# Four weight matrices of the last stage: split at the place of use instead of in the scores stage; the bias of the output projection computed as rows

**Profiler page.** The page is one execution under the profiler, slowest core; times in us unless marked ns, Lnnn a source line. Parts: engine busy times, 40 slices in busy tenths (PEclk is TensorE's granted clock), DMA queues, the critical chain, the costliest instruction groups (busy, mean ns, idle before and its releaser), DMA issues.

```text
span 2982.7 us, 38389 instructions
## 1 busy us (share of the span) xinstructions
PE 2945.2 (99%) x14480; PEld 2483.0 (83%) x14480; DVE 1587.5 (53%) x1976; ACT 1139.0 (38%) x1562; POOL 186.9 (6%) x273
## 2 busy tenths in 40 slices
PE   8999999999999999999999999999999999999997
PEld 7888888888888888888888888898999988888786
DVE  4337354342334734434257666674565542999993
ACT  3235222532223522253223222233333334566684
POOL 4000001001000000100110000001101110000000
PEclk9999999999999999999999999999999999999999
DMA  5222244354322324446395243254555547676511
GB/s 172 98 86 99 98 136 142 131 198 148 120 98 85 101 97 141 146 133 194 139 251 174 57 103 82 57 142 139 144 145 143 155 141 251 227 246 224 214 38 15
DMA packets 270240, 410.87 MB, mean 138 GB/s; under 512 B 19632, under 2 KB 200144, under 8 KB 268960
## 3 DMA queue, kind: packets, MB, share of 16 engines
q1 hardware_dynamic: 242336, 324.59, 35.2%
q0 software_dynamic: 25424, 84.33, 8.6%
q10 hardware_dynamic: 2352, 0.17, 0.1%
HBM read 314.64 MB, written 94.38 MB: 137 GB/s over the span
## 4 chain that ended last, share of the span: by engine, by line
PE 90%; DVE 6%; ACT 1%; issue 1%; DMA 1%; SPq 0%; POOL 0%; DVEq 0%; ACTq 0%; POOLq 0%
PE acc L416 24%; PE acc L418 24%; PE acc L417 24%; PE stat L416 4%; PE stat L417 4%; PE stat L418 4%; PE stat L645 3%; DVE u L2337 1%; DVE sq L2307 1%; DVE u L2295 1%; DVE sq L2315 0%; DVE n L2332 0%; DVE x L172 0%; DMA pre<-in_x_units 0%; PE stat L964 0%
## 5 line engine op out<-in xcount | busy, mean ns | idle before, releaser
L172 DVE TENSOR_TENSOR ws<-raw,ws 128x1024 fp32r<-128x1024 f32 x270 | 320.0, 1222 | 741.2 <-ACT ws L167 741.0
L167 ACT CAST ws<-raw 128x1024 fp32r<-128x1024 f32 x272 | 274.0, 1052 | 819.8 <-PE acc L418 759.0
L416 PE MATMUL acc<-x,ws 128*128 128x512 f32 x1152 | 449.9, 391 | 9.4 <-DVE x L322 9.4
L417 PE MATMUL acc<-x,ws 128*128 128x512 f32 x1152 | 448.9, 390 | 0.0
L418 PE MATMUL acc<-x,ws 128*128 128x512 f32 x1152 | 448.7, 389 | 0.0
L416 PE MATMUL acc<-h,ws 128*128 128x512 f32 x1024 | 399.2, 390 | 0.0
L418 PE MATMUL acc<-h,ws 128*128 128x512 f32 x1024 | 398.4, 389 | 0.0
L417 PE MATMUL acc<-h,ws 128*128 128x512 f32 x1024 | 398.3, 389 | 0.0
L416 PEld LDWEIGHTS acc<-x,ws 128*128 128x128 f32 x1152 | 216.6, 188 | 55.2 <-issue 9.3
L417 PEld LDWEIGHTS acc<-x,ws 128*128 128x128 f32 x1152 | 216.7, 188 | 45.5 <-issue 0.5
L418 PEld LDWEIGHTS acc<-x,ws 128*128 128x128 f32 x1152 | 216.6, 188 | 45.1
(11 more groups left out here) (203 smaller groups left out, 4836.0 us busy)
## 6 DMA issues: line engine op xcount, KB each, us to landing
raw<-in_w_units SPq DMA_DIRECT2D x272, 512.0 KB, 4.1
h<-s_scr SPq DMA_DIRECT2D x256, 256.0 KB, 5.2
s_scr<-tmp POOLq DMA_DIRECT2D x128, 256.0 KB, 3.9
h<-a_scr SPq DMA_DIRECT2D x64, 512.0 KB, 6.2
a_scr<-raw POOLq DMA_DIRECT2D x48, 512.0 KB, 4.9
raw<-in_late_units SPq DMA_DIRECT2D x43, 512.0 KB, 5.7
ri_scr<-stage SPq DMA_DIRECT2D x32, 512.0 KB, 7.1
ri<-ri_scr SPq DMA_DIRECT2D x16, 1024.0 KB, 6.3
```

What stands on the lines that cost most here:

```text
L167: nc.scalar.copy(dst[0], m.raw[:, k, :]).then_inc(s.hi_done, 1)
L172: nc.vector.tensor_tensor(dst[1], m.raw[:, k, :], dst[0].bitcast(F32), ALU.subtract).then_inc(s.lo_done, 1)
L416: nc.tensor.matmul(out, stationary[0], moving[0], start=start, stop=False)
L417: nc.tensor.matmul(out, stationary[0], moving[1], start=False, stop=False)
```

**Timings so far.**

- time, median of three: 2985.68 us (2985.39 to 2987.49)
- the profiled execution: 2984.34 us
- its span in the trace: 2982.7 us
- TensorE busy: 2945.2 us, 99%
- VectorE busy: 1587.5 us, 53%
- ScalarE busy: 1139.0 us, 38%
- GpSimd busy: 186.9 us, 6%
- granted TensorE clock, mean: 0.995

**Task.**

```python
sr, si = enc(x; er_*), enc(x; ei_*)              # two 2048-wide encoders, (B, N, D)
q, k, v = projections of sr and si                # real and imaginary
w = softmax(|q k*| / sqrt(HD))
attn_r = (w vr) @ Wo_r.T + bo_r                   # with vr = sr @ Wv_r.T + bv_r
attn_i = (w vi) @ Wo_i.T + bo_i                   # so bv enters as bv @ Wo.T + bo
R, I = attn_r, attn_i through int_Wr, int_Wi      # one pair of matrices for each n
f = cos(phase between states) * strength
sup = sum f * (R, I)
mr = sup_r @ meas_Mr.T - sup_i @ meas_Mi.T ; mi = sup_r @ meas_Mi.T + sup_i @ meas_Mr.T
amp = sqrt(mr**2 + mi**2)                         # sup normalised by its norm
z = gelu(layernorm(amp @ post_W.T + post_b))
h1 = relu(concat(z, x) @ W_top1 + b_top1)         # z's part is 512 x 512, x's part comes from an earlier stage
h2 = relu(h1 @ W_top2 + b_top2) ; y = h2 @ W_top3
```

**Patch.** The splitting in the scores stage is gone, with its scratch memory. The four matrices come raw into the last stage, in the same two buffers as the others, and both engines cut them there: 8 cuts more on each. The rows of constants (`load_rows`) are loaded behind the last cut. The orders of the last stage on every engine are new. The bias is made as two rows of 512 (16 matmuls with `bv` as stationary), copied to SBUF by ScalarE, and turned into columns by 8 small matmuls. Tiles 5 and 7 of x's part have a buffer of their own.

```diff
--- before.py
+++ after.py
 def qk_scalar / qk_vector: step
-        if isinstance(i, int) and i == 0:
-            split_hi(nc, act, m, s, k)          # VectorE: split_lo; GpSimd: split_pool
 def load_matrix(sp, io, m, s, index):
-    if index == 0:
-        sp.wait_ge(s.split_stored, 2 * SPLIT * 32)
 def values_tensor
-    def project_bias():
+    def bias_rows():
         pe.wait_ge(s.lo_done, 2 * (LATE_PAIR + 4))
         pe.wait_ge(s.bv_done, 2)
-        for e in range(2 * C):
-            ri, ec = divmod(e, C)
+        pe.wait_ge(s.wt_lo, 2)
+        for ri in range(2):
             for j in range(PAIRS):
                 for part in range(2):
-                    last = nc.tensor.matmul(m.stat[:, 3, 2 * e:2 * e + 2], matrix(m, 2 + ri, j, bass.ts(ec, P))[part],
-                                            m.bv[:, ri, j, :], start=j == 0 and part == 0, stop=j == PAIRS - 1 and part == 1)
+                    last = nc.tensor.matmul(m.stat[0:2, 2 + ri, :], m.bv[:, ri, j, :], matrix(m, 2 + ri, j, slice(0, D))[part],
+                                            start=j == 0 and part == 0, stop=j == PAIRS - 1 and part == 1)
+            last.then_inc(s.bias_done, 1)
+
+    def bias_columns():
+        pe.wait_ge(s.table_loaded, 16)
+        pe.wait_ge(s.bv_done, 4)
+        for e in range(2 * C):
+            last = nc.tensor.matmul(m.stat[:, 3, 2 * e:2 * e + 2], m.raw[0:2, 0, bass.ts(e, P)], m.table[0:2, 0:2],
+                                    start=True, stop=True)
         last.then_inc(s.bias_done, 1)
...
         for g in range(GROUPS):
             weigh(t, g)
+            if isinstance(t, int) and t == 0 and g == GROUPS - 1:
+                bias_rows()
...
         if isinstance(t, int) and t == 0:
-            project_bias()
+            bias_columns()
             pe.wait_ge(s.bo_done, 1)
         project(t, more)
 def values_scalar
+    def copy_bias_rows():                        # behind ot_hi(0, GROUPS - 1)
+        act.wait_ge(s.lo_done, 2 * (LATE_PAIR + 4))
+        for ri in range(2):
+            act.wait_ge(s.bias_done, ri + 1)
+            nc.scalar.copy(m.raw[0:2, 0, bass.ts(ri, 512)], m.stat[0:2, 2 + ri, :]).then_inc(s.bv_done, 1)
 constants of the last stage
-LATE_ORDER = ... + [M_FIRST + 4]
+LATE_ORDER = ... + [M_FIRST + k for k in range(5)]
+PART_SPARE = (5, 7)
+def x_part(m, x):
+    return m.h[:, 1, 6144:6656].bitcast(F32).rearrange("p (c r) -> p c r", c=C) if x in PART_SPARE else m.x_part[:, :, :]
 def final_sync
-    load_unit(M_AT, 0)
-    load_split(0)
-    load_split(1)
+    load_unit(stream_place(I_STEPS) + 0, 0)
+    load_unit(stream_place(I_STEPS) + 0, 1)
     store(29)
-    load_rows()
+    load_unit(stream_place(I_STEPS) + 1, 0)
     store(30)
+    load_unit(stream_place(I_STEPS) + 1, 1)
     load(12)
-    load_split(2)
-    load_split(3)
+    load_unit(M_AT + 2, 0)
+    load_unit(M_AT + 2, 1)
     store(31)
+    load_unit(M_AT + 3, 0)
+    load_unit(M_AT + 3, 1)
     load(13)
+    load_unit(M_AT + 4, 0)
+    load_rows()
 def final_tensor (its order from the end of interfere on)
+    measure(0, 0)
     interfere(15, 1, 2)
-    measure(0, 0)
     measure(1, 0)
     measure(0, 1)
     measure(0, 2)
+    measure(2, 0)
     measure(1, 1)
+    turn_amp(0)
+    measure(1, 2)
+    post(0)
     turn(5)
...
     turn_amp(5)
-    turn(7)
+    top(3)
     turn_h1(3)
     turn_z(4)
     post(5)
     last_top(3)
+    turn(7)
+    top(4)
     measure(7, 0)
-    top(4)
-    measure(7, 1)
     turn_h1(4)
     turn_amp(6)
     turn_z(5)
+    measure(7, 1)
+    post(6)
     measure(7, 2)
-    post(6)
+    last_top(4)
     top(5)
-    last_top(4)
     turn_amp(7)
+    turn_h1(5)
     turn_z(6)
-    turn_h1(5)
     post(7)
     last_top(5)
     top(6)
 def final_vector (final_scalar has the same cuts; 4 late_cut are of meas_Mr and meas_Mi)
-    last_cut()
+    late_cut(I_STEPS, 0, 0)
     add_terms(10)
+    late_cut(I_STEPS, 0, 1)
     weigh(10)
+    late_cut(I_STEPS, 1, 0)
     add_up(10)
     units(11)
+    late_cut(I_STEPS, 1, 1)
     pairs(11)
+    directions(12)
     cosines(11)
+    invert(12)
+    post_cut(0)
     second_terms(11)
-    directions(12)
+    post_cut(1)
     add_terms(11)
+    amp_squared(0)
     weigh(11)
-    invert(12)
+    top_cut(0)
     add_up(11)
+    top_cut(1)
     units(12)
+    amp_lo(0)
+    pairs(12)
+    directions(13)
+    last_cut()
 def final_pool
     def load_x_part(x):
-        if x:
-            pool.wait_ge(s.topped, x)
-        pool.dma_start(m.x_part[:, :, :], io.top_scr[...]).then_inc(s.x_part_loaded, 16)
+        if x == PART_SPARE[0]:
+            pool.wait_ge(s.measured, ROWS)
+        elif x:
+            pool.wait_ge(s.topped, x - (x > PART_SPARE[0]))
+        if x >= PART_SPARE[0]:
+            pool.wait_ge(s.x_part_loaded, 16 * x)
+        pool.dma_start(x_part(m, x), io.top_scr[...]).then_inc(s.x_part_loaded, 16)
```

More of the change, by code:

```diff
@@ L661, in scores_tensor @@
         step(*divmod(n, 8), n + 1 < STEPS_Q)
[L664 to L685, removed]
 def magnitudes(nc, act, m, s, t):
@@ L1043, in tile @@
             ot_hi(t, g)
+            if isinstance(t, int) and t == 0 and g == GROUPS - 1:
+                copy_bias_rows()
             if g + 2 < GROUPS:
@@ L1229 @@
 M_FIRST = 4 + 2 * N
-LATE_ORDER = list(range(4)) + [4 + 2 * N_OF[step] + mat for step in LOADING for mat in range(2)] + [M_FIRST + 4]
-SPLIT = 4
-SPLIT_SLOTS = (2, 3, 0, 1)
+LATE_ORDER = list(range(4)) + [4 + 2 * N_OF[step] + mat for step in LOADING for mat in range(2)] + [M_FIRST + k for k in range(5)]
 def stream_place(step):
@@ L1357, in load_unit @@
         sp.dma_start(m.raw[:, k, :], io.late_units[LATE_ORDER[at] * 2 + k]).then_inc(s.raw_loaded[k], 16)
[L1359 to L1363, removed]
     def load_rows():
-        sp.wait_ge(s.lo_done, (LATE_PAIR + M_AT) * 2 + 1)
+        sp.wait_ge(s.lo_done, (LATE_PAIR + M_AT + 4) * 2 + 1)
         sp.wait_ge(s.rows_made, 16)
@@ L1402, in final_sync @@
     load_quarter(2)
+    store(1)
     load_unit(stream_place(2) + 0, 1)
-    store(1)
     load_unit(stream_place(2) + 1, 0)
+    store(2)
     load_unit(stream_place(2) + 1, 1)
-    store(2)
     load_unit(stream_place(3) + 0, 0)
@@ L1426, in final_sync @@
     store(9)
+    load(2)
     load_unit(stream_place(6) + 1, 0)
-    load(2)
     load_unit(stream_place(6) + 1, 1)
@@ L1446, in final_sync @@
     store(15)
+    load(5)
     store(16)
-    load(5)
     load_quarter(10)
@@ L1452, in final_sync @@
     load_unit(stream_place(10) + 1, 1)
+    load(6)
     store(18)
-    load(6)
     load_unit(stream_place(11) + 0, 0)
@@ L1486, in final_sync @@
     load(11)
-    load_unit(M_AT, 0)
-    load_split(0)
-    load_split(1)
+    load_unit(stream_place(I_STEPS) + 0, 0)
+    load_unit(stream_place(I_STEPS) + 0, 1)
     store(29)
-    load_rows()
-    store(30)
-    load(12)
-    load_split(2)
-    load_split(3)
-    store(31)
-    load(13)
+    load_unit(stream_place(I_STEPS) + 1, 0)
+    store(30)
+    load_unit(stream_place(I_STEPS) + 1, 1)
+    load(12)
+    load_unit(M_AT + 2, 0)
+    load_unit(M_AT + 2, 1)
+    store(31)
+    load_unit(M_AT + 3, 0)
+    load_unit(M_AT + 3, 1)
+    load(13)
+    load_unit(M_AT + 4, 0)
+    load_rows()
     load(14)
@@ L1550, in measure @@
             pe.wait_ge(s.sup_minus, x + 1)
+            if x == 0:
+                pe.wait_ge(s.lo_done, (LATE_PAIR + M_AT + 2) * 2)
         elif x:
@@ L1605, in top @@
         for c in range(C):
-            last = nc.tensor.matmul(bank(m, TOP_BANK)[:, bass.ts(c, P)], m.x_part[:, c, :], m.table[:, :],
+            last = nc.tensor.matmul(bank(m, TOP_BANK)[:, bass.ts(c, P)], x_part(m, x)[:, c, :], m.table[:, :],
                                     start=False, stop=c == C - 1)
@@ L1658, in final_tensor @@
     interfere(6, 1, 0)
+    turn(0)
     interfere(6, 1, 1)
-    turn(0)
     interfere(6, 1, 2)
@@ L1671, in final_tensor @@
     interfere(8, 1, 0)
+    turn(1)
     interfere(8, 1, 1)
-    turn(1)
     interfere(8, 1, 2)
@@ L1698, in final_tensor @@
     interfere(12, 1, 1)
+    turn(3)
     interfere(12, 1, 2)
-    turn(3)
     interfere(13, 0, 0)
@@ L1723, in final_tensor @@
     measure(0, 2)
+    measure(2, 0)
     measure(1, 1)
+    turn_amp(0)
+    measure(1, 2)
+    post(0)
     turn(5)
-    measure(2, 0)
+    measure(2, 1)
     measure(3, 0)
[L1728 to L1731, removed]
     measure(2, 2)
+    measure(3, 1)
     measure(4, 0)
+    measure(4, 1)
     turn_amp(1)
     turn_z(0)
-    measure(3, 1)
     measure(3, 2)
+    measure(5, 0)
     post(1)
-    measure(5, 0)
-    measure(4, 1)
     top(0)
-    turn(6)
+    measure(4, 2)
     turn_h1(0)
@@ L1745, in final_tensor @@
     turn_z(1)
-    measure(4, 2)
+    measure(5, 1)
+    turn(6)
+    post(2)
     last_top(0)
-    post(2)
-    measure(5, 1)
     top(1)
     measure(6, 0)
+    turn_h1(1)
     turn_amp(3)
@@ L1754, in final_tensor @@
     measure(6, 1)
-    turn_h1(1)
+    post(3)
     measure(5, 2)
-    post(3)
+    last_top(1)
     top(2)
-    last_top(1)
```

(371 more changed lines are left out.)

16 lines of the change are left out of this document (6 added, 10 removed).

**Outcome.** The kernel needs nearly the same time, 0.19% less.

| | before | changed |
|---|---|---|
| time, median of 18 runs | 2985.6 us (2981.7 to 2989.4) | 2979.5 us (2977.6 to 2984.4) |
| ratio | | 0.9981 (95%: 0.9974 to 0.9987) |
| ratio on another chip, 12 runs | | 0.9974 (0.9966 to 0.9983) |
| span of the profiled execution | 2982.7 us | 2976.9 us |
| TensorE busy | 2945.2 us | 2936.9 us |

What follows compares the result with a forecast made beforehand. TensorE was taken to bound the kernel, busy for 2945.2 of 2982.7 us. The bias (5.5 us) and the last tile (2.2 us) sum to 7.7 us less, giving 2978.0 us, between 2972.0 and 2987.0.

Steps and rivals of the forecast that it cites:

- The bias, 5.5 us forecast: Ahead of the output projection: 4.2 us less matmul time, 2.3 us back from the clock, 1 us against; net 5.5 us.
- That the clock is a cause of its own: Behind the 64 two-column matmuls: granted clock 0.50 for five microseconds to 2015 would stay 1.00 with wide matmuls, returning 2.3 us.
- The second buffer for x's part, 2.2 us forecast: Last tile's top: the 3.8 us wait for x's part ends 2.2 us earlier, when z's low part is ready.
- Splitting in the scores stage worth nothing to TensorE: Scores stage: splitting there moved no wait of TensorE, so removing it gives nothing.
- Eight more cuts of weight matrices in the last stage mostly hidden, new waits no larger than those that go: Last stage: 9.4 us more on VectorE, mostly hidden by the new order; the 2.25 us stall offsets new small waits.
- The way to the other side: Last stage: late loads stall VectorE, TensorE waits 15 us at turn 5, first post and tail; 2993 us, chance 0.13 (slower).

**Why the prediction was right, and where its steps missed.**

The forecast was 2978.0 us, between 2972 and 2987, and the kernel takes 2979.5 us against 2985.6 (ratio 0.9981). By the ratio this is 0.19% faster, just inside the band of 0.2% either way that had a chance of 0.27; the one beyond it had 0.60, and the interval (0.9974 to 0.9987) takes in both. **The main cause of the gain is the bias of the output projection and the second buffer for x's part; the splitting moved into the last stage, with the new orders there, costs time.** With the kernel before given only the new bias and the buffer, the ratio was 0.9966 and 0.9955 on two chips; the whole change had 0.9974 beside the second of these and 0.9981 on a third. With only the old bias put back into the changed kernel it was 0.9997, and with only the single buffer put back 0.9995: the gain was gone either way.

**The bias, 5.5 us forecast from fewer and wider matmuls and a clock that stays up: right in its place, smaller in the whole kernel.** The 64 two-column matmuls behind full weight loads took 9.8 us; 16 wide ones and 8 small ones take 3.9 and 1.9 us. With 0.84 us of waiting for the last cut, the output projection starts 3.16 us sooner after the same instruction, and the stretch behind it is 2.0 us shorter because the granted clock is 1.00 (2.4 GHz) where it was 0.50 (1.2 GHz): 5.15 us in all. The kernel before with the new bias alone was 4.0 us faster by the medians (2985.9 against 2989.9 us, ratio 0.9990, 0.9981 to 0.9999). The changed kernel comes to the values 1.2 us later, with a longer wait for loads of the scores stage, and so did that one; the forecast had no such term, and its cause is open.

**That the clock is a cause of its own: right, and shown.** In the kernel before, the clock fell to 0.5 during the 64 matmuls of two columns, though TensorE shows as busy all the while: they started 112 ns apart at first, and 213 ns apart in the last 25. The same 64 weight loads with 128 moving columns started 112 ns apart to the end and took 7.26 us in place of 9.79, the clock stayed at 1.00, and the ratio was 0.9981 (0.9972 to 0.9990) with no other edit. The Trainium skill, "TensorE: Matmul & The Clock Gate", section "What's actually happening", says: "the default state is throttled, and activity releases the throttle." The trace agrees that the half level is the one the clock goes back to, and shows it do so with TensorE busy for 5.00 of 5.00 us. The section "LDWEIGHTS (loading the stationary operand)" of the page "TensorE: Matmul & The Clock Gate" of the Trainium skill sets the price of a weight load by its columns, by which 128 of them come to an estimate of 107 ns. The trace is near it: 112 ns from one to the next at full clock, with two moving columns and with 128. With the bias made as rows the clock does not always stay up either: in two of seven profiled executions with the new bias it fell for a while behind it (0.66 between 2010 and 2015 in one), and the stretch from the output projection to the wait near 2405 was 394.8 us in place of 393.2.

**The second buffer for x's part, 2.2 us forecast from a shorter wait at the last tile's top: the mechanism was right, the size too small.** With the new bias and the old orders of the last stage the last top's wait fell from 4.6 us (3.8 in the kernel before) to the 1.7 us in which z's low part is missing, as forecast. But the last stage became 4.3 us shorter: the forecast had left out that the clock fell to 0.66 for five microseconds behind the long wait, 1.7 us, and the wait itself was longer than in the one trace that it had read. It counted the wait and not the clock behind it, although it counted just that for the bias. By the medians of the whole kernel the buffer is worth more: 7.6 us beside the new bias alone (2985.9 to 2978.3 us), 5.1 us in the changed kernel (2987.8 to 2982.7). Single traces do not place the rest.

**Splitting in the scores stage worth nothing to TensorE: right.** In the kernel with the new bias and the buffer, with the splitting removed there and as many bytes loaded in the last stage, the kernel had 0.9963 against 0.9955 with it, and the last stage took 527.16 us with and without it.

**Eight more cuts of weight matrices in the last stage mostly hidden, new waits no larger than those that go: this step missed.** The stall of 2.25 us near 2811 did go, with the clock behind it, and one of 1.7 us near 2852. But VectorE was then busy for 39.7 of 40 us, from 37.5, and TensorE got new waits later: 4.1 us of idle time between 2880 and 2920 in one execution and 5.5 in another, where the kernel with bias and buffer alone has 0.02. Over the last stage TensorE was idle for 12.8 and 14.8 us in the changed kernel, for 10.9 and 10.3 us with bias and buffer alone; by medians on one chip the changed kernel was 5 us slower (2982.7 against 2977.5 us). One new wait is plain: the top of tile 4 came 7.0 us after tile 3 had freed the buffer of x's part (10.3 us in the old orders), its load took 7.5 and 8.9 us in two executions where it took 3.3 us in the kernel before, and TensorE stood for 0.95 and 2.37 us. Why that load was slower is open, as is how much of the 5 us belongs to the cuts and how much to the orders: these were not tried apart.

So the total came out near the forecast by luck, because two errors met. Bias and buffer alone made the kernel 11.6 and 12.3 us faster by the medians on two chips, where the forecast had 7.7; the moved splitting with its orders took some 5 us of that back, where the forecast had nothing. The way to the other side (VectorE's list held up by late loads, 15 us of waits, 2993 us) did not come, though for the moved splitting its direction was the right one.

**What to carry to other kernels.**

Read the granted clock beside every wait and every run of narrow matmuls on TensorE: here 1.7 us more were lost behind waits of 2.25 and 3.8 us, and 64 two-column matmuls cost 4.5 us beyond their 7.3 us at full clock (2.5 in the block and 2.0 behind it). If one operand of a product has only a few columns, try it as the stationary operand and move the wide matrix. Before moving work from a stage where the engines have room into the stage where VectorE is full, ask what it frees; here it freed nothing, and leaving it where it was gave the faster kernel (2977.5 against 2982.7 us).

**What was not expected of the hardware.**

More moving columns made the same 64 weight loads faster, because the clock stayed up: 7.26 us with 128 columns, 9.79 with two, and 112 ns from one to the next with either as long as the clock was at 1.00. And executions of one kernel spread by up to 13 us on a chip (before: 2986.1 us with a mean clock of 0.996 to 2998.8 us with 0.992): where the clock falls changes from one execution to the next. With the same kernel (new bias and second buffer) it stayed at 1.00 behind the bias in one execution and was 0.66 from 2010 to 2015 in another.
